# Deformable convolution sampled from a table of projected rows in place of gathered pixels that are turned and multiplied

## The chip, the cores and the metric

The kernel runs on one core of one Trainium2 chip. The time is the device time of one execution in microseconds: 3223.96 us in the median of three runs (3218.06 to 3226.09). All tensors are float32.

## The reference, cut to what matters

For each of 8 images of 128 channels and 56 x 56 pixels: a group norm, a 3 x 3 convolution that gives 18 offsets a pixel, nine samples a pixel at the shifted places, and a product of the samples with nine 128 x 128 matrices. Then causal attention over the 3136 pixels as tokens, and a feed-forward layer in which each of 64 experts picks 8 tokens.

```
offset = conv(x, offset_w) + offset_b                  # x: group norm of the input
p  = p0 + tap + offset;  q = floor(p)                  # per pixel and tap, clipped to the padded image
g_lt = (1 - (py - qlt_y)) * trunc(1 - (px - qlt_x))    # 0 unless px is a whole number
g_rb = (1 - (qrb_y - py)) * trunc(1 - (qrb_x - px))
g_lb = (1 - (py - qlt_y)) * (1 - (qrb_x - px))
g_rt = (1 - (qrb_y - py)) * (1 - (px - qlt_x))
x_off = g_lt*x[qlt_y,qlt_x] + g_rb*x[qrb_y,qrb_x] + g_lb*x[qlt_y,qrb_x] + g_rt*x[qrb_y,qlt_x]
y = x + sum over taps of conv_w[tap] @ x_off[tap]      # stride-3 conv over the nine samples
t = y as tokens;  t += attention(layernorm(t));  t += experts(layernorm(t))
```

Because of the truncation at most two of the four neighbours of a sample have a weight that isn't zero, so a sample is `wa * first + wb * second`.

## The kernel before

An image is 25 tiles of 128 tokens; the 200 tiles of all images are the steps of one long loop (`for step in range(END)`), written out for each engine, and semaphores tie the engines together. The order on an engine is the order of the program text; no planner reorders it. In step `s` several tiles are in work at once: the convolution of tile `s`, the attention scores of tile `s - 6` (`LAG_S`), the weighted sum of tile `s - 7` (`LAG_V`), its end and the expert's layer norm for tile `s - 8` (`LAG_T`). Work that comes once per image (statistics, offsets, keys, values, queries, gate logits) is in the table `MISC`, by step of the image and by place in the step: "E" early, "F" before the first transpose of probabilities, "M" in the first inner round, "L" last. All of it shares one PSUM bank, `bank_misc`.

The convolution before, per tile:

- SP writes, once an image, a table in DRAM (`load_table`, L357): each row of 1 KB holds the two neighbours of one sample, from the raw input, with its channels. Images alternate between two tables. The part for the next image is cut into pieces of steps 2, 6, 7, 11 and 15.
- POOL gathers nine times 128 rows of 1 KB (L461) into `g`, a ring of five tiles. It may fill a slot when TensorE has turned the samples of five steps ago.
- ACT scales the first half of each row by `wa` (`scale_first`, L484), DVE adds `wb` times the second half (`add_second`, L707). This runs one step ahead (tile `step + 1`).
- TensorE turns the nine sample tiles and one tile of weights `u` (`turn_samples`, L960 and L963), ACT copies them out of PSUM times the group norm's scale (`keep_samples`, L490), TensorE multiplies by nine matrices and adds the norm's shift (`products`, L971 and L975) into `bank_conv`, DVE adds this to the token tile `t1` (L805) and takes the statistics for the layer norm.
- `shift` (L885, L506) is the product of the norm's shift with the nine matrices, once an image.

The banks `bank_r`, three of them, are shared by the turned samples and the turned probabilities (`ring_order`). Masked scores go through `bank_s` (two banks) to DVE (L717), the exponential is ACT's (L564) and opened step `v + 7` of its tile.

Before step 0 the offsets of image 0 are computed in seven chunks of eight rows (L892, turned at L897), the indices follow on DVE (L653 to L698), then the first gather. After step 215 a second part (experts, output) begins; the change doesn't touch it.

## Time and profile before

| | us |
|---|---|
| median of three runs | 3223.96 |
| the profiled execution, its time | 3224.32 |
| its span | 3222.5 |
| TensorE matmuls busy | 2879.5 (89%) |
| DVE busy | 1898.4 (59%) |
| ACT busy | 1828.7 (57%) |
| POOL busy | 1765.1 (55%) |
| gathers on the DMA engines | 25.9% of 16 engines |
| queue of SP on the DMA engines | 15.7% of 16 engines |

Shares are of the whole span, which has three parts of different kinds: a start up to the first sum of a tile at 105.9 us, the loop, and the second part of some 350 us. A share is read in the stretch that it belongs to. POOL's issue gap between two gathers doesn't count as busy.

### The profile page before, as it was taken

To read this page: it belongs to the slowest core of one execution; us is meant where nothing else is said; L and a number is where in the kernel's file an instruction comes from. 1 tells how busy PE (TensorE), PEld (TensorE's weight loads), DVE (VectorE), ACT (ScalarE), POOL (GpSimd) and SP (SyncE) were. 2 spreads that over 40 slices of the span, in tenths; PEclk is the share of its full clock that TensorE was granted. 3 is DMA by queue.
4 is the path that set the end of the run, shared out by engine and by line. 5 is a ranking of instruction groups with operands and counts; after the bars stand their busy time and mean duration, and the time that the engine had idled before them with its cause. 6 is when DMAs were issued, how large, how long until landed. Compare 5 with 4: busy or idle time off the path is not lost. (4 is left out here: it accounts for less than half of the span.)

```text
span 3222.5 us, 53916 instructions
## 1 busy us (share of the span) xinstructions
PE 2879.5 (89%) x19490; PEld 2193.0 (68%) x19490; DVE 1898.4 (59%) x7142; ACT 1828.7 (57%) x4004; POOL 1765.1 (55%) x1815
## 2 busy tenths in 40 slices
PE   4498999999999999999999999999999998999455
PEld 2466776777777776777767777777777776776332
DVE  1456664766576665766487656766476657654224
ACT  1355665666566666666566656666566666654120
POOL 1777764775467645765377545765477557700000
PEclk9699999999999999999999999999999999999677
DMA  5634333543355334633255234633354224300697
GB/s 148 201 111 129 115 111 108 147 134 90 89 148 155 94 92 115 174 106 100 82 149 152 87 93 117 174 106 95 103 138 126 85 86 113 113 4 8 219 341 281
DMA packets 265861, 405.97 MB, mean 126 GB/s; under 512 B 44681, under 2 KB 175977, under 8 KB 265083
## 3 DMA queue, kind: packets, MB, share of 16 engines
q0 software_dynamic: 86400, 236.04, 25.9%
q1 hardware_dynamic: 175323, 153.11, 15.7%
q10 hardware_dynamic: 3872, 13.37, 1.0%
q8 instruction: 155, 2.54, 0.3%
q14 instruction: 111, 0.91, 0.1%
HBM read 368.42 MB, written 85.35 MB: 141 GB/s over the span
## 5 line engine op out<-in xcount | busy, mean ns | idle before, releaser
L461 POOL DMA_INDIRECT g<-pair_table,idx x1800 | 1752.9, 974 | 1054.2 <-issue 524.3
L1007 PE MATMUL bank_o<-vals,prob_t 128*128 128x128 f32 x5200 | 699.4, 280 | 50.0 <-ACT prob_t L497 48.5
L497 ACT ACTIVATE prob_t<-bank_r 128x512 f32<-128x512 f32 (+3 forms) x728 | 395.0, 547 | 603.3 <-PE bank_r L994 597.7
L717 DVE CUSTOM_DVE_ANT_0 prob<-bank_s,mask 128x512 f32<-128x512 f32 (+3 forms) x728 | 453.9, 631 | 461.4 <-PE bank_s L985 458.4
L1007 PEld LDWEIGHTS bank_o<-vals,prob_t 128*128 128x128 f32 x5200 | 635.8, 193 | 83.7 <-ACT prob_t L497 73.2
L985 PE MATMUL bank_s<-keys,qt 128*128 128x512 f32 (+3 forms) x1456 | 662.5, 560 | 17.5 <-DVE cmax L717 17.5
L484 ACT ACTIVATE g<-g,wa 128x128 f32<-128x128 f32 x1800 | 564.3, 390 | 72.5 <-DMA g<-pair_table,idx 72.4
L707 DVE SCALAR_TENSOR_TENSOR g<-g,wb 128x128 f32<-128x128 f32 x1800 | 502.3, 346 | 113.4 <-ACT g L484 112.6
L971 PEld LDWEIGHTS bank_conv<-convw_t,smp_t 128*128 128x128 f32 x3600 | 455.4, 198 | 97.9 <-ACT smp_t L490 56.8
L971 PE MATMUL bank_conv<-convw_t,smp_t 128*128 128x128 f32 x3600 | 492.1, 284 | 32.3 <-ACT smp_t L490 32.2
L994 PE MATMUL bank_r<-ident,prob 128*128 128x128 f32 x2600 | 415.9, 278 | 1.8 <-ACT prob L564 1.8
L994 PEld LDWEIGHTS bank_r<-ident,prob 128*128 128x128 f32 x2600 | 308.1, 143 | 117.2 <-issue 89.0
L985 PEld LDWEIGHTS bank_s<-keys,qt 128*128 128x128 f32 x1456 | 234.6, 192 | 204.6 <-DVE cmax L717 123.2
L564 ACT ACTIVATE prob<-prob,nmax 128x128 f32<-128x128 f32 (+24 forms) x200 | 334.9, 1675 | 11.6 <-DVE nmax L818 11.0
L490 ACT ACTIVATE smp_t<-bank_r,rs 128x384 f32<-128x384 f32 (+1 forms) x600 | 326.0, 613 | 10.4 <-PE bank_r L960 6.0
L960 PE MATMUL bank_r<-ident,g 128*128 128x128 f32 x1800 | 254.0, 284 | 60.8 <-DVE g L707 60.7
L960 PEld LDWEIGHTS bank_r<-ident,g 128*128 128x128 f32 x1800 | 209.0, 145 | 94.0 <-DVE g L707 85.0
L805 DVE TENSOR_TENSOR t<-bank_conv,t 128x128 f32<-128x128 f32 x200 | 57.8, 289 | 304.2 <-PE bank_conv L975 303.5
L892 PE MATMUL bank_misc<-xpad,offw_t 128*32 128x448 f32 x1008 | 140.6, 557 | 8.0 <-DVE pos L729 5.6
L765 DVE SCALAR_TENSOR_TENSOR t<-bank_o,inv_total,t 128x128 f32<-128x128 f32 x200 | 70.2, 351 | 70.9 <-PE bank_o L1007 32.9
L1116 POOL MEMSET pooled_t<- 128x2048 f32 x1 | 1.8, 1804 | 195.4 <-POOLq L220 195.4
L975 PE MATMUL bank_conv<-shift,smp_t 9*128 9x128 f32 x400 | 97.0, 322 | 0.0
(155 smaller groups left out, 2325.5 us busy)
## 6 DMA issues: line engine op xcount, KB each, us to landing
pair_table<-in_dram SPq DMA_DIRECT2D x224, 224.0 KB
g<-pair_table,idx POOLq DMA_INDIRECT x1800
w1s<-in_dram SPq DMA_DIRECT2D x16, 1024.0 KB, 7.4
w2s<-in_dram SPq DMA_DIRECT2D x16, 1024.0 KB, 11.1
xpad<-in_dram SPq DMA_DIRECT2D x8, 1568.0 KB, 15.8
t<-in_dram SPq DMA_DIRECT2D x48, 256.0 KB, 4.2
t_dram<-t SPq DMA_DIRECT2D x48, 256.0 KB
stage<-t_dram SPq DMA_DIRECT2D x8, 832.0 KB, 7.4
```

Of the source, the lines that this page charges most:

```text
L461: pool.indirect_dma_start(g[t % RING][:, n, :], None, pair_table[b % 2], bass.IndirectOffsetOnAxis(ap=idx[:, b % 2, i * TAPS + n:i * TAPS ...
L484: last = act.activation(first, first, ACT.Copy, scale=wa[:, b % 2, i * TAPS + n:i * TAPS + n + 1])
L490: act.activation(smp_t[p][:], ring_bank(("smp", t, p))[:, 0:(3 if p < PIECES - 1 else 4) * P], ACT.Copy, scale=rs[:, b % 2:b % 2 + 1]).the ...
L497: act.activation(prob_t[q % 2][:, 0:w], ring_bank(("prob", t, c))[:, 0:w], ACT.Copy)\
L564: act.activation(row, row, ACT.Exp, bias=nmax[r][:, 0:1], accum_out=total[r][:, 0:1])\
L707: last = dve.scalar_tensor_tensor(first, g[t % RING][:, n, C:], wb[:, b % 2, i * TAPS + n:i * TAPS + n + 1], first, ALU.mult, ALU.add)
L717: dve.tensor_tensor_reduce(prob_at(t, k0, w), bank_s[q % 2][:, 0:w], m, 1.0, NEG, ALU.add, ALU.max, cmax[t % 2][:, c:c + 1]).then_inc(scor ...
L960: last = pe.transpose(bank[:, n * P:(n + 1) * P], g[step % RING][:, 3 * p + n, 0:C], ident[:])
L971: pe.matmul(conv_ps, smp_t[p][:, n * P:(n + 1) * P], convw_t[:, 3 * p + n, :], start=(p == 0 and n == 0), stop=False)
L985: pe.matmul(bank_s[q % 2][:, 0:w], qt[k % 2][:, at:at + P], key_chunk(tb, k0, w), start=True, stop=True).then_inc(scored, 1)
L994: last = pe.transpose(ring_bank(use)[:, n * P:(n + 1) * P], prob_at(v, k0 + n * P, P), ident[:])
L1007: last = pe.matmul(attn_ps, prob_t[q % 2][:, n * P:(n + 1) * P], vals[:, slot(tb, at), :], start=(at == 0), stop=(at == ti))
```

## The change

The product with the nine matrices is moved ahead of the sampling: a sample is linear in the pixels, so the pixels can be multiplied first. TensorE multiplies two padded rows of the normalised image (padded to 64 a row, so 128 pixels, a "row tile") by the nine matrices in three pieces of 384 columns (`project_rows`). ACT copies the pieces out (`keep_rows`, three buffers `rows_out`), and SP stores each row tile twice (`store_rows`) to a table with one plane for each tap, in which a cell holds a pixel and the pixel below it, 1 KB as before. 28 row tiles make an image. POOL gathers as before, nine times 128 rows of 1 KB a tile, now of products. ACT scales and DVE adds as before, now for tile `step` in place of `step + 1`. What was turned and multiplied on TensorE is a sum over nine taps on DVE.

Also: `bank_conv` becomes a fourth `bank_r`; the zero border is part of the projected rows but for four rows of cells; `u`, `shift` and the second half of the index work go; the exponential of a tile moves from the start of a step to the end of the one before; in the steady loop the row tiles of the next image lie in steps 5 to 21 (two a step, one in steps 7 to 12), and the gathers of the next image wait until all are stored. Image 0 has its 28 row tiles before step 0: two per chunk of offsets, then the other 14.

```diff
+XW = 64
+BLOCK = 2 * XW
+PLANE = HP * BLOCK
+ROW_TILES = H // 2
+ROW_BUFS = 3
+ROW_STEPS = [s for s in range(5, 22) for _ in range(1 if 7 <= s <= 12 else 2)]
-TABLE_STEPS, LOAD_STEP = (2, 6, 7, 11, 15), 15
+LOAD_STEP = 22
...
 SP:
+            def store_rows(k, n):
+                at = ROW_TILES * k + n
+                after(rows_ev, PIECES * (at + 1))
+                for j, y in ((0, 1 + 2 * n), (1, 2 * n)):
+                    sp.dma_start(cells[k % 2][y * XW:(y + 2) * XW, j], rows_out[at % ROW_BUFS][:])                      .then_inc(rows_stored[at % ROW_BUFS], 16)
...
 POOL:
                 after(indexed, b + 1)
-                after(table_in[b % 2], 16 * 4 * (H // TABLE_ROWS) * (b // 2 + 1))
-                after(smp_tp, PIECES * (t - RING + 1))
+                for r in range(ROW_BUFS):
+                    after(rows_stored[r], 32 * len(range(r, ROW_TILES * (b + 1), ROW_BUFS)))
+                after(t1_done, t - RING + 1)
...
 ACT:
-            def keep_samples(t, p):
-                b = t // TILES
-                after(smp_tp, PIECES * t + p + 1)
-                act.activation(smp_t[p][:], ring_bank(("smp", t, p))[:, 0:(3 if p < PIECES - 1 else 4) * P], ACT.Copy,
-                               scale=rs[:, b % 2:b % 2 + 1]).then_inc(smp_ev, 1)
+            def keep_rows(k, n):
+                at = ROW_TILES * k + n
+                after(rows_stored[at % ROW_BUFS], 32 * (at // ROW_BUFS))
+                for p in range(PIECES):
+                    after(rows_mm, PIECES * at + p + 1)
+                    act.activation(rows_out[at % ROW_BUFS][:, 3 * p:3 * p + 3, :],
+                                   ring_bank(("rows", k, n, p))[:, 0:3 * P]
+                                   .rearrange("x (t c) -> x t c", t=3), ACT.Copy).then_inc(rows_ev, 1)
...
 DVE, last in a step:
+                    after(sampled, PIECES * (step + 1))
+                    taps = g[step % RING][:, :, 0:C]
+                    link(dve.tensor_tensor(taps[:, 0:4], taps[:, 0:4], taps[:, 4:8], ALU.add))
+                    link(dve.tensor_tensor(taps[:, 0:2], taps[:, 0:2], taps[:, 2:4], ALU.add))
+                    after(xt_in[k % T1_GROUPS], 16 * (k // T1_GROUPS + 1))
+                    dve.tensor_tensor(row, taps[:, 8], row, ALU.add)
+                    link(dve.tensor_tensor(taps[:, 0], taps[:, 0], taps[:, 1], ALU.add))
+                    dve.tensor_tensor(row, taps[:, 0], row, ALU.add).then_inc(t1_done, 1)
...
 TensorE:
+            def project_rows(k, n):
+                after(normalised, k + 1)
+                at = (1 + 2 * n) * XW
+                for p in range(PIECES):
+                    free_ring(("rows", k, n, p))
+                    pe.matmul(ring_bank(("rows", k, n, p))[:, 0:3 * P], xpad[:, at:at + 2 * XW],
+                              convw_t[:, 3 * p:3 * p + 3, :].rearrange("c t o -> c (t o)"), start=True, stop=True)\
+                      .then_inc(rows_mm, 1)
...
+            fill_misc(("gstat", 0, 0))
+            for c in range(OFF_CHUNKS):
+                for n in range(2 * c, 2 * c + 2):
+                    project_rows(0, n)
+                fill_misc(("chunk", 0, c))
+                if c % 2 or c == OFF_CHUNKS - 1:
+                    fill_misc(("turn", 0, c // 2))
+            for n in range(2 * OFF_CHUNKS, ROW_TILES):
+                project_rows(0, n)
```

TensorE in step 17 of an image, before. `bank_s` are scores, `bank_r<-ident,prob` turned probabilities, `bank_o` the weighted sum, L907 the values.

```order
L960 MATMUL bank_r<-ident,g 128x128 x9
L963 MATMUL bank_r<-ident,u 128x128
L985 MATMUL bank_s<-keys,qt 128x512 x3
L907 MATMUL bank_misc<-wv_t,keys 128x128 x4
L971 MATMUL bank_conv<-convw_t,smp_t 128x128 x6
L994 MATMUL bank_r<-ident,prob 128x128 x4
L971 MATMUL bank_conv<-convw_t,smp_t 128x128 x3
L975 MATMUL bank_conv<-shift,smp_t 128x128
L994 MATMUL bank_r<-ident,prob 128x128 x4
L1007 MATMUL bank_o<-vals,prob_t 128x128 x4
```

And the same step after the change.

```order
L963 MATMUL bank_s<-keys,qt 128x512 x3
L902 MATMUL bank_misc<-wv_t,keys 128x128 x4
L872 MATMUL bank_r<-convw_t,xpad 128x384 x3
L972 MATMUL bank_r<-ident,prob 128x128 x8
L985 MATMUL bank_o<-vals,prob_t 128x128 x4
L906 MATMUL bank_misc<-keys,wqk 128x512
L972 MATMUL bank_r<-ident,prob 128x128 x3
L985 MATMUL bank_o<-vals,prob_t 128x128 x7
L872 MATMUL bank_r<-convw_t,xpad 128x384 x3
```

Ten transposes and ten products went; two row tiles came, one ahead of the turned probabilities and one at the step's end.

DVE in step 17, before: from the masked scores (L717) to the start of the next step (L762).

```order
L717 ISA prob,cmax<-bank_s,mask 128x512
L717 ISA cmax 128x1
L805 TENSOR_TENSOR t<-bank_conv,t 128x128
L807 BN_STATS bn_a<-t 128x6
L808 BN_AGGR mv_a<-bn_a 128x2
L818 TENSOR_REDUCE nmax<-cmax 128x1
L707 SCALAR_TENSOR_TENSOR g<-g,wb 128x128 x9
L681 SCALAR_TENSOR_TENSOR u<-prob,wa 128x225
L681 SCALAR_TENSOR_TENSOR u<-prob,u 128x225
L688 TENSOR_TENSOR prob<-prob 128x25x9
L681 SCALAR_TENSOR_TENSOR u<-prob,u 128x225 x2
L762 RECIPROCAL inv_total<-total 128x1
```

DVE in the same step after the change.

```order
L708 ISA prob,cmax<-bank_s,mask 128x512
L708 ISA cmax 128x1
L796 TENSOR_REDUCE nmax<-cmax 128x1
L698 SCALAR_TENSOR_TENSOR g<-g,wb 128x128 x9
L805 TENSOR_TENSOR g<-g 128x4x128
L806 TENSOR_TENSOR g<-g 128x2x128
L808 TENSOR_TENSOR t<-g,t 128x128
L809 TENSOR_TENSOR g<-g 128x128
L810 TENSOR_TENSOR t<-g,t 128x128
L812 BN_STATS bn_a<-t 128x6
L813 BN_AGGR mv_a<-bn_a 128x2
L686 SCALAR_TENSOR_TENSOR prob<-prob 128x25x9
```

The sum for the token tile moved from before the nine additions to behind them, and is five operations instead of one.

## Rows read from the trace of the kernel before

**Rows 1.** Busy us (instructions) of each engine by stretch, clock, DMA share.

```profile
106.00:420.00 314.00, 267.24 (x1685) 204.62 (x1685) 182.73 (x723) 179.05 (x423) 238.76 (x248) 0.91 0.44 130
1484.00:1840.00 356.00, 340.00 (x2309) 261.73 (x2309) 229.09 (x873) 223.68 (x491) 219.48 (x226) 0.99 0.42 118
1484.00:1575.00 91.00, 87.13 (x571) 67.68 (x571) 51.74 (x200) 56.45 (x108) 46.34 (x49) 0.98 0.31 92
1575.00:1616.00 41.00, 38.15 (x276) 30.14 (x275) 16.68 (x75) 22.15 (x50) 12.85 (x14) 0.96 0.37 105
1616.00:1680.00 64.00, 59.66 (x444) 43.46 (x443) 53.94 (x180) 42.82 (x107) 49.43 (x48) 1.00 0.59 153
1680.00:1796.00 116.00, 111.06 (x731) 85.77 (x730) 77.12 (x296) 73.09 (x168) 84.24 (x88) 1.00 0.47 133
1796.00:1840.00 44.00, 44.00 (x295) 34.68 (x295) 29.61 (x124) 29.17 (x60) 26.63 (x29) 1.00 0.33 96
2552.00:2874.00 322.00, 305.33 (x2010) 239.88 (x2011) 202.68 (x780) 207.30 (x461) 171.72 (x176) 0.97 0.30 85
2874.00:3222.00 348.00, 228.84 (x1716) 158.30 (x1713) 118.33 (x344) 84.47 (x139) 2.73 (x3) 0.81 0.53 197
```

**Rows 2.** Two of the gathers in order of time: start us, us.

```profile
94.48 0.95 POOL L461 DMA_INDIRECT g<-pair_table,idx  x1 [0.30 <-issue]
95.73 0.95 POOL L461 DMA_INDIRECT g<-pair_table,idx  x1 [0.30 <-issue]
```

**Rows 3.** TensorE's matmuls over one step of image 5, in order of time.

```profile
1999.34 1.15 PE L960 MATMUL bank_r<-ident,g 128*128 128x128 f32 x9
...
2000.43 1.25 PE L985 MATMUL bank_s<-keys,qt 128*128 128x512 f32 x4
...
2001.51 1.50 PE L971 MATMUL bank_conv<-convw_t,smp_t 128*128 128x128 f32 x12
...
2002.85 0.60 PE L994 MATMUL bank_r<-ident,prob 128*128 128x128 f32 x4
...
2003.29 0.83 PE L971 MATMUL bank_conv<-convw_t,smp_t 128*128 128x128 f32 x6
...
2004.47 1.16 PE L1007 MATMUL bank_o<-vals,prob_t 128*128 128x128 f32 x8
```

**Rows 4.** Groups by line and shape: busy us, mean ns, idle before.

```profile
L885 PE MATMUL bank_misc<-convw_t,nb 128*9 128x128 f32 x144 | 22.5, 326 | 3.1 <-DVE nb L639 3.1
...
L985 PE MATMUL bank_s<-keys,qt 128*128 128x384 f32 x96 | 41.7, 517 | 0.0
...
L805 DVE TENSOR_TENSOR t<-bank_conv,t 128x128 f32<-128x128 f32 x200 | 57.8, 289 | 304.2 <-PE bank_conv L975 303.5
...
L660 DVE TENSOR_TENSOR prob<-prob,pos 128x450 f32<-128x450 f32 x8 | 4.9, 616 | 0.0
...
L681 DVE SCALAR_TENSOR_TENSOR u<-prob,u 128x225 f32<-128x225 f32 x24 | 9.5, 397 | 0.8
...
L490 ACT ACTIVATE smp_t<-bank_r,rs 128x384 f32<-128x384 f32 x400 | 209.0, 573 | 6.2 <-PE bank_r L960 6.0
```

**Rows 5.** The start of the program, in order of time.

```profile
37.15 3.00 ACT L474 ACTIVATE xpad<-xpad,nb,rs 128x3136 f32<-128x3136 f32 x1 [3.64 <-DVE nb L639]
...
81.60 1.09 POOL L461 DMA_INDIRECT g<-pair_table,idx  x1 [71.65 <-DVE idx L676]
```

**Rows 6.** SP's queue in 38:73, 73.6:78.2, 80:135: packets, MB, share; one landing.

```profile
q1 hardware_dynamic: 11666, 5.86, 55.6%
...
q1 hardware_dynamic: 2037, 1.02, 75.5%
t<-in_dram SPq DMA_DIRECT2D x4, 256.0 KB, 4.7
...
q1 hardware_dynamic: 12294, 7.55, 50.2%
```

**Rows 7.** The highest DMA share of a stretch, columns as in rows 1.

```profile
80.00:100.00 20.00, 0.72 (x3) 0.50 (x3) 5.92 (x17) 2.67 (x9) 14.13 (x15) 0.50 0.89 233
```

More of the change, by code:

```diff
@@ L91, in misc_order @@
 def misc_order():
[L93 removed]
+    order = [("gstat", 0, 0)]
     for c in range(OFF_CHUNKS):
@@ L99, in misc_order @@
         for place in "EFML":
-            order += [u for u in misc_at(step, place) if u[0] not in ("gstat", "shift", "chunk", "turn") or u[1] > 0]
+            order += [u for u in misc_at(step, place) if u[0] not in ("gstat", "chunk", "turn") or u[1] > 0]
     return order
@@ L587, in _ @@
                     if early and pieces:
-                        scale_first(step + 1, pieces.pop(0))
+                        scale_first(step, pieces.pop(0))
                 for p in pieces:
-                    scale_first(step + 1, p)
+                    scale_first(step, p)
+                for k, n in rows[1:]:
+                    keep_rows(k, n)
                 for use in misc_at(step, "L"):
@@ L594, in _ @@
                     normalise(b + 1)
+                t = step - LAG_S
+                if 0 <= t < ALL:
+                    r = t % 2
+                    after(max_done, t + 1)
+                    after(t2_done, t - 1)
+                    row = prob_at(t, 0, (t % TILES + 1) * P)
+                    act.activation(row, row, ACT.Exp, bias=nmax[r][:, 0:1], accum_out=total[r][:, 0:1])\
+                       .then_inc(exp_done, 1)
         @block.vector
@@ L881, in fill_misc @@
                     last = pe.matmul(bank_misc[:, 0:2], group[:], mv_x[:], start=True, stop=True)
-                elif what == "shift":
-                    after(affine_done, b + 1)
-                    for k in range(TAPS):
-                        last = pe.matmul(bank_misc[0:TAPS, 0:P], nb[:, TAPS - 1 - k:2 * TAPS - 1 - k],
-                                         convw_t[:, k, :], start=(k == 0), stop=(k == TAPS - 1))
                 elif what == "chunk":
                     after(normalised, b + 1)
-                    rows = xpad[:].rearrange("p (y x) -> p y x", x=WP)
+                    rows = xpad[:].rearrange("p (y x) -> p y x", x=XW)
                     for k in range(TAPS):
```

282 lines of the change are left out of this document (107 added, 175 removed), and 2 rows, old and new, of the table MISC.

## The prediction

> **What bounds the kernel now.** I read the table of stretches first [rows 1]. Of image 4's 356 us TensorE's matmuls fill 340.0, against 229.1 for DVE, 223.7 for ACT and 219.5 for POOL, and DMA stands at a share of 0.42. So TensorE sets the pace of every image from the second on, at full clock (0.99). POOL's figure hides a floor: its gathers start 1.25 us apart while it waits for nothing but issue [rows 2], nine make 11.25 us a step and 25 steps 281 us, so POOL has some 70 us an image to spare, no more. Within the image the stretches differ, and the sum below goes by them: steps 0 to 4 (91 us, TensorE 87.1), 5 and 6 (41, 38.2), 7 to 12 (64 us, TensorE 59.7 and DVE already 53.9), 13 to 21 (116, 111.1) and 22 to 24 (44, 44.0). Image 0 takes 314 us with TensorE at 267, close to POOL's floor. The last 348 us, the second part, are untouched and stay.
>
> **What TensorE loses and gets.** I take the time from start to start, since busy times of pipelined matmuls overlap. In a step of image 5 [rows 3] the ten transposes of samples run from 1999.34 to the scores at 2000.43 (1.09 us), six products from 2001.51 to 2002.85 (1.34), three products and the shift term from 2003.29 to 2004.47 (1.18): 3.6 us a step, 90 an image. The nine shift matmuls go too, 22.5 us over 8 images [rows 4], 2.8 each. Added are 84 matmuls of 384 columns an image. No such product stands in the trace. The scores in rows 3 take 1.08 us for 640 columns (2000.43 to 2001.51), so 384 cost 0.65; the busy time of a 384-column score is 0.87 (41.7 us over 48 pairs) [rows 4]. That is 1.95 us a row tile by the one and 2.6 by the other. I take 2.0, since the waiting engine behind it sees starts and not ends: 56 us an image. Net TensorE gives back about 37 us an image of 25 steps.
>
> **What DVE gets.** Per step one sum from PSUM (289 ns) [rows 4] becomes five between SBUF tiles of 512, 256 and three times 128 columns. A sum of 450 columns takes 616 ns, one of 225 columns 397 [rows 4], so about 0.97 ns a column and 0.18 fixed: 0.68 + 0.43 + 3 x 0.29 = 1.98, an addition of 1.7 us a step, 42 an image. The index work falls from 16 to 13 operations of 0.4 us, one us an image. This work stands last in DVE's row of a step, behind the nine additions and ahead of the next step's first masked scores; TensorE has two score banks and waits for those. Where DVE is nearly full (steps 7 to 12) nothing hides it.
>
> **What ACT gets.** 75 evictions of samples an image go and 84 of 384 columns at 573 ns [rows 4] come; to within 3 us the same, and ACT has over 100 us to spare. The exponential now ends a step instead of opening the next, and in step 4 it stands behind the normalisation of 3.0 us [rows 5], which row tiles at step 5 wait for too: 3 us an image.
>
> **What DMA gets.** Each row tile is stored twice, 1152 pieces of 512 B each, so 28 x 2304 = 64,512 pieces an image in place of 12,544. A queue of 512 B packets alone costs 26.7 ns of one engine each (35 us x 16 x 0.556 over 11,666) and, for the loads of tokens, 27.3 (4.6 x 16 x 0.755 over 2,037) [rows 6]. Beside gathers it is 35.9 (55 x 16 x 0.502 over 12,294) [rows 6]. The trace has no such store from SBUF. I take 27.3, of the loads that use SBUF and come nearest to all 16 engines: 110 us an image if they are full; the high end is 145. In the steady part the stores lie in steps 5 to 21. In steps 13 to 21 there are 18 tiles: 41,472 x 27.3 / 16 = 71 us, and beside them what is there now, 0.47 x 116 = 54.5 [rows 1], less 4.5 for six old table pieces and 3 for an image load that moves to step 22: 47. Together 118 us for a stretch in which TensorE needs 111 - 9 x 3.6 + 18 x 2.0 = 115 and POOL 101. So there DMA is level with TensorE.
>
> The Trainium skill, "DMA: Bandwidth & Descriptors", section "Anatomy of one DMA", puts a transfer issued by GpSimd at about 2.0 us fixed plus its bytes over 436 GB/s; by that a store of 576 KB would be 3.35 us, and 56 one after another 188 us an image rather than 110. Four loads of 256 KB, whose landing is 4.7 us in the median, ran at a share of 0.755 within 4.6 us [rows 6], so here queued transfers share the fixed part, and I do not add it.
>
> **Prologue.** Today the first gather starts at 81.6 us [rows 5], when the indices are ready. Now it must wait for the whole table of image 0, whose rows need the normalised image (37.15 + 3.0) [rows 5]. The first tile is out at about 43; with DMA full the table ends at 43 + 110 + 2.5 = 156. TensorE has 28 x 2.0 + 7 groups of offsets (about 3 us each) = 77 us at full clock, but stands for DMA between tiles and fell to 0.50 where it was idle [rows 7]; at half clock it would need about 155. I take 167 for the first gather, 85 later than now; ends +75 and +110.
>
> **Sum.** Steady image: steps 0 to 4: 87.1 - 18 = 69, with the gap of today and DVE's heavy steps 1 and 3: 74. Steps 5 and 6: 38.2 - 7.2 - 2.8 + 8 = 36, gap 2, normalisation 3: 41. Steps 7 to 12: DVE 53.9 + 10.2 = 64, POOL 67.5, TensorE 50: 67. Steps 13 to 21: DMA 118, TensorE 115: 120. Steps 22 to 24: TensorE 33, DVE 29.6 + 5.1 = 35: 37. That is 339 against 355.4 (images 1 to 6 lie between the first sums at 420.3 and 2552.4), so 6 x -16.4 = -98. Image 0: TensorE gets cheaper, POOL's 281 stays: 300, -14. Image 7 has no rows to make: TensorE 305 - 90 = 215, POOL 281 with its start-up: -37. With +85 the sum is -64: 3224.3 - 64 = **3160 us**. The profiled execution stands 0.4 us above the median of the runs, so nothing is to be corrected.
>
> **Rivals.** *Balanced engines overlap cleanly.* Each stretch takes its largest busy time: 69 + 38 + 64.5 + 115 + 34.5 = 321 an image, prologue +75, images 0 and 7 -14 and -45: -190, 3034 us. For it: today's gap is under 5% of an image. Against: it was one engine then, and now DVE, POOL, DMA and TensorE lie within a few per cent of each other, all in order.
>
> *DMA takes over (slower).* The place is steps 13 to 21. At 35.9 ns a piece [rows 6] the stores are 93 us, with 47 beside them 140, and at the highest share seen, 0.89 [rows 7], 157 us; ACT then waits for one of three row buffers and TensorE behind it. Images 1 to 6 take 376 (+124), image 0 +23, the prologue +109, image 7 -37: 3443 us. It decides from 131 us for that stretch on, where gains and prologue cancel. For it: the one stretch with table pieces beside gathers shows this price. Against: those pieces went DRAM to DRAM at a share that alone stopped at 0.556, and that looks like fewer engines doing it, while the token loads reached 0.755.
>
> *The gain goes into new waits.* At a step's start TensorE had 1.09 us of transposes and 1.34 of products ahead of the first transpose of probabilities, which waits for the exponential; both covers go, and a row tile of 2.0 stands there in 17 of 25 steps only. If each step loses 0.6 us of it and DVE's tail costs as much again now and then, an image is 353 and the end is where it was with the prologue's 85 and image 7's gain: +34 - 14 = about 3240; without the second loss 3224. I put it at 3224.
>
> **Numbers.** Chances: forecast 0.44 (its own range 3100 to 3220), clean overlap 0.17, DMA 0.24 (3260 to 3480), new waits 0.15. About 0.3%, 10 us, is what a measurement of this kernel can tell from no change. Faster: 0.40 + 0.17 + 0.04 = 0.61. Same: 0.03 + 0.06 = 0.09. Slower: 0.01 + 0.05 + 0.24 = 0.30. The range 3020 to 3330 leaves out about 0.07 of the clean overlap and 0.12 of the DMA case.
>
> **What would show it.** Right: first gather near 167; a row tile's three matmuls near 2.0 us; DVE busy up by about 330 us to 2230; store packets near 27 ns in the prologue; DMA share 0.9 or more in steps 13 to 21; POOL waiting for stored rows at step 22. Wrong: ACT waiting long for row buffers (DMA case), transposes of probabilities waiting on the exponential (new waits), packets well over 30 ns with the queue alone, or steady images over 350 us.

## The result and the profile after

The changed kernel is slower: 3509.87 us in the median of eight runs (3499.32 to 3517.05) against 3227.09 (3218.06 to 3231.97) on the same chip, a ratio of 1.0873 (95%: 1.0855 to 1.0891). Forecast were 3160 us and a range up to 3330. The profiled execution has a span of 3492.7 us at a mean clock of 0.909, 270.2 more than before; its time, 3494.55 us, lies 15 us below the median, so the stretches here show 270 of the 283 us between the medians. By stretches of the program, cut at the last addition into the first token tile of an image:

| | before | after | difference | forecast |
|---|---|---|---|---|
| up to the first sum of a tile | 105.9 | 182.8 | +77 | +85 |
| image 0 | 314.4 | 332.2 | +18 | -14 |
| images 1 to 6, each | 355.4 | 389.7 | +34.3 | -16.4 |
| images 1 to 6 together | 2132 | 2338 | +206 | -98 |
| from image 7's start to the end | 670.1 | 639.5 | -30.6 | -37 |

So the prologue and the last image came out nearly as forecast, and images 1 to 6 went the other way. The page's first part and its groups, first of engines (busy, share, instructions), then lines (busy us, mean ns, idle before and by whom it ended):

```profile
PE 2738.2 (78%) x14690; PEld 1800.0 (52%) x14690; DVE 2214.6 (63%) x7910; ACT 1817.1 (52%) x4068; POOL 1768.4 (51%) x1813
...
L963 PE MATMUL bank_s<-keys,qt 128*128 128x512 f32 (+3 forms) x1456 | 705.2, 587 | 239.4 <-DVE cmax L708 228.4
...
L494 ACT ACTIVATE rows_out<-bank_r 128x384 f32<-128x384 f32 x672 | 324.4, 491 | 488.3 <-PE bank_r L872 441.4
L872 PE MATMUL bank_r<-convw_t,xpad 128*128 128x384 f32 x1344 | 494.7, 507 | 23.6 <-ACT rows_out L494 16.7
...
L805 DVE TENSOR_TENSOR g<-g 128x512 f32<-128x512 f32 x200 | 138.4, 692 | 4.6
...
L806 DVE TENSOR_TENSOR g<-g 128x256 f32<-128x256 f32 x200 | 85.0, 425 | 6.8
```

DVE is busy for 2214.6 us (forecast 2230). The five sums take 692, 425, 294, 284 and 292 ns, 1.99 us as forecast. TensorE's busy time did fall, by 141 us, and yet the program got longer: the first line says who made it stand, its scores waiting for DVE's `cmax` in 228 us. ACT's copies of row tiles waited for TensorE and not for the stores.

The stretches of image 4 after the change follow (columns as in [rows 1]), the whole image first. They are cut where the end of tile `s - 8` begins on DVE, at a step's start. [rows 1], by which the forecast went, is cut at the sums of the tiles, which stood in the middle of a step before and stand at its end now. So the lengths before are given in both cuts, and what the forecast is held against is its change of a stretch.

```profile
1684.00:2073.00 389.00, 326.21 (x1707) 215.61 (x1706) 268.86 (x968) 222.25 (x500) 218.47 (x225) 0.93 0.62 176
1667.90:1759.40 91.50, 73.55 (x400) 53.48 (x400) 61.44 (x232) 44.19 (x92) 50.40 (x54) 0.89 0.28 84
1759.40:1798.80 39.40, 35.56 (x228) 24.52 (x227) 19.08 (x75) 25.88 (x49) 17.04 (x19) 1.00 0.55 164
1798.80:1880.00 81.20, 65.06 (x313) 35.77 (x312) 66.23 (x217) 44.72 (x114) 57.23 (x56) 0.85 0.72 211
1880.00:2015.20 135.20, 118.00 (x579) 77.87 (x577) 90.41 (x328) 83.80 (x196) 66.91 (x71) 0.97 0.79 225
2015.20:2057.10 41.90, 34.20 (x194) 23.98 (x193) 31.87 (x125) 23.86 (x51) 26.95 (x29) 0.96 0.63 164
```

| steps | 0-4 | 5-6 | 7-12 | 13-21 | 22-24 | image |
|---|---|---|---|---|---|---|
| before, cut as in [rows 1] | 91 | 41 | 64 | 116 | 44 | 356 |
| forecast, same cut | 74 | 41 | 67 | 120 | 37 | 339 |
| forecast change | -17 | 0 | +3 | +4 | -7 | -17 |
| before, cut at the steps' starts | 84.6 | 48.0 | 66.7 | 114.6 | 41.9 | 355.8 |
| after, same cut | 91.5 | 39.4 | 81.2 | 135.2 | 41.9 | 389.2 |
| measured change | +6.9 | -8.6 | +14.5 | +20.6 | 0 | +33.4 |

No engine is full in any of the long stretches. Over the image TensorE is busy for 326 of 389 us, DVE for 269, POOL for 218 and the DMA share is 0.62. In steps 0 to 4, where no row tile is made and hardly anything stored (DMA 0.28), TensorE is busy for 73.6 of 91.5 us. An engine's load does not explain such a stretch; the waits between the engines are looked at next.

The waits in image 4 (total us, times, longest), first before, then after:

```profile
PEld bank_s L985 <- DVE cmax L717: 16.0, 17, 1.6
...
PE bank_o L1007 <- ACT prob_t L497: 4.0, 6, 1.1
...
PE bank_s L985 <- DVE cmax L717: 2.7, 5, 0.8
```

```profile
PEld bank_s L963 <- DVE cmax L708: 44.0, 17, 5.3
DVE g L698 <- ACT g L485: 32.4, 18, 5.5
PE bank_s L963 <- DVE cmax L708: 30.1, 14, 4.5
...
PEld bank_o L985 <- ACT prob_t L502: 26.7, 33, 2.1
...
PE bank_o L985 <- ACT prob_t L502: 16.8, 26, 1.8
```

TensorE's wait for a bank of scores grew from 2.7 us with none over 0.8 to 30.1 with one of 4.5; its wait for the turned probabilities from 4.0 to 16.8. How one of them comes about is seen between steps 2 and 3 of image 4, in order of time on DVE and TensorE (start, us, engine):

```profile
1713.65 0.42 DVE L708 CUSTOM_DVE_ANT_0 prob<-bank_s,mask 128x256 f32<-128x256 f32 x1 [0.28 <-PE bank_s L963]
...
1714.00 1.66 DVE L698 SCALAR_TENSOR_TENSOR g<-g,wb 128x128 f32<-128x128 f32 x6
1715.58 0.15 DVE L796 TENSOR_REDUCE nmax<-cmax 128x1 f32<-128x6 f32 x1
1715.70 0.69 DVE L805 TENSOR_TENSOR g<-g 128x512 f32<-128x512 f32 x1
...
1716.45 1.88 PE L963 MATMUL bank_s<-keys,qt 128*128 128x512 f32 x4
...
1717.41 0.29 DVE L810 TENSOR_TENSOR t<-g,t 128x128 f32<-128x128 f32 x1
1717.74 0.29 DVE L812 BATCH_NORM_STATS2 bn_a<-t 128x6 f32<-128x128 f32 x1
1718.17 1.84 DVE L628 BATCH_NORM_STATS2 bn_x<-xpad 128x6 f32<-128x512 f32 x3
...
1720.77 0.35 DVE L752 SCALAR_TENSOR_TENSOR t<-bank_o,inv_total,t 128x128 f32<-128x128 f32 x1
...
1721.59 0.66 DVE L708 CUSTOM_DVE_ANT_0 prob<-bank_s,mask 128x512 f32<-128x512 f32 x1
...
1722.31 2.07 PE L963 MATMUL bank_s<-keys,qt 128*128 128x512 f32 x2 [3.98 <-DVE cmax L708]
```

TensorE begins the new step's scores at 1716.45, fills both banks and stands. DVE masked the old step's last scores at 1713.65 and has, in order, six additions of samples, the maximum, the sum (1715.70 to 1717.70) and its statistics, the image's statistics (L628) and the end of tile `s - 8` (L752); it masks the first new scores at 1721.59, and TensorE goes on at 1722.31 after 3.98 us. I call what DVE has to do between the last masked scores of a step and the first of the next its **tail**; here it is 7.5 us. The same place in the kernel before:

```profile
1522.30 0.42 DVE L717 CUSTOM_DVE_ANT_0 prob<-bank_s,mask 128x256 f32<-128x256 f32 x1 [0.27 <-PE bank_s L985]
...
1525.09 1.15 PE L960 MATMUL bank_r<-ident,g 128*128 128x128 f32 x9
...
1526.18 1.88 PE L985 MATMUL bank_s<-keys,qt 128*128 128x512 f32 x4
...
1527.57 0.66 DVE L717 CUSTOM_DVE_ANT_0 prob<-bank_s,mask 128x512 f32<-128x512 f32 x1
...
1528.29 1.12 PE L985 MATMUL bank_s<-keys,qt 128*128 128x512 f32 x2 [0.23 <-DVE cmax L717]
```

The tail was 4.9 us there (1522.72 to 1527.57), the image's statistics included; the single sum stood elsewhere in these steps. TensorE had ten transposes, 1.09 us in all, ahead of its scores, and waited 0.23 us. So of the 3.75 us by which the wait grew here, some 2.6 are the longer tail (the five sums and their statistics) and 1.1 the transposes that are gone. The wait has a second price, in the windows before and behind it:

```profile
1717.50:1722.30 4.80, 0.83 (x2) 0.00 (x0) 4.56 (x15) 2.37 (x2) 3.41 (x4) 0.98 0.23 67
1722.30:1727.00 4.70, 3.92 (x7) 1.07 (x8) 1.26 (x4) 0.68 (x1) 3.48 (x5) 0.66 0.33 101
1727.00:1740.00 13.00, 11.83 (x77) 8.92 (x77) 7.53 (x29) 8.71 (x17) 2.56 (x3) 1.00 0.10 30
```

Behind the wait the granted clock falls to 0.66, that is partly at 1.2 GHz, and is back at 1.00 (2.4 GHz) from 1727 on. Two score matmuls take 2.07 us there, where the four before the wait took 1.88. The Trainium skill, "TensorE: Matmul & The Clock Gate", Part 1, says the same in general: throttled is the default and activity releases it; at this place the trace agrees: the clock is lower behind the wait and full again further on.

### The profile page after: what moved, and what is told of

It reads as the page before. It is cut to its first block and busy times, and to the rows that moved or that the text cites. A ratio compares the mean times of both kernels' runs of the same rounds, so it can differ in the third digit from the quotient of the medians.

```text
span 3492.7 us, 45429 instructions
## 1 busy us (share of the span) xinstructions
PE 2738.2 (78%) x14690; PEld 1800.0 (52%) x14690; DVE 2214.6 (63%) x7910; ACT 1817.1 (52%) x4068; POOL 1768.4 (51%) x1813
## 5 line engine op out<-in xcount | busy, mean ns | idle before, releaser
L463 POOL DMA_INDIRECT g<-tap_table,idx x1800 | 1756.6, 976 | 1346.3 <-issue 554.7
L963 PE MATMUL bank_s<-keys,qt 128*128 128x512 f32 (+3 forms) x1456 | 705.2, 587 | 239.4 <-DVE cmax L708 228.4
L985 PE MATMUL bank_o<-vals,prob_t 128*128 128x128 f32 x5200 | 753.4, 292 | 172.7 <-ACT prob_t L502 151.3
L985 PEld LDWEIGHTS bank_o<-vals,prob_t 128*128 128x128 f32 x5200 | 668.6, 201 | 253.5 <-ACT prob_t L502 227.4
L494 ACT ACTIVATE rows_out<-bank_r 128x384 f32<-128x384 f32 x672 | 324.4, 491 | 488.3 <-PE bank_r L872 441.4
L872 PE MATMUL bank_r<-convw_t,xpad 128*128 128x384 f32 x1344 | 494.7, 507 | 23.6 <-ACT rows_out L494 16.7
L872 PEld LDWEIGHTS bank_r<-convw_t,xpad 128*128 128x128 f32 x1344 | 249.7, 197 | 195.9 <-issue 47.2
L805 DVE TENSOR_TENSOR g<-g 128x512 f32<-128x512 f32 x200 | 138.4, 692 | 4.6
L887 PEld LDWEIGHTS bank_misc<-xpad,offw_t 128*32 128x32 f32 x1008 | 41.0, 125 | 115.6 <-issue 89.0
L806 DVE TENSOR_TENSOR g<-g 128x256 f32<-128x256 f32 x200 | 85.0, 425 | 6.8
L752 DVE SCALAR_TENSOR_TENSOR t<-bank_o,inv_total,t 128x128 f32<-128x128 f32 x200 | 70.2, 351 | 26.8 <-PE bank_o L985 11.1
```

Source lines behind the costliest of these rows:

```text
L463: pool.indirect_dma_start(g[t % RING][:, n, :], None, tap_table[b % 2], bass.IndirectOffsetOnAxis(ap=idx[:, b % 2, i * TAPS + n:i * TAPS + ...
L494: act.activation(rows_out[at % ROW_BUFS][:, 3 * p:3 * p + 3, :], ring_bank(("rows", k, n, p))[:, 0:3 * P] .rearrange("x (t c) -> x t c", t ...
L872: pe.matmul(ring_bank(("rows", k, n, p))[:, 0:3 * P], xpad[:, at:at + 2 * XW], convw_t[:, 3 * p:3 * p + 3, :].rearrange("c t o -> c (t o)" ...
L887: last = pe.matmul(bank_misc[q * OFF_COLS:(q + 1) * OFF_COLS, 0:OFF_W] .rearrange("o (y x) -> o y x", x=W), offw_t[:, k, :], rows[:, y:y + ...
L963: pe.matmul(bank_s[q % 2][:, 0:w], qt[k % 2][:, at:at + P], key_chunk(tb, k0, w), start=True, stop=True).then_inc(scored, 1)
L985: last = pe.matmul(attn_ps, prob_t[q % 2][:, n * P:(n + 1) * P], vals[:, slot(tb, at), :], start=(at == 0), stop=(at == ti))
```

## Experiments

Theory A: the sum in DVE's tail is the cause. Rivals: B, the stores and their DMA time; C, the new place of the exponential; D, the loss of TensorE's cover (the transposes and products ahead of the turned probabilities, which is work that filled a wait); E, DVE's larger load wherever it stands. The ratios are to the kernel before, measured beside each version; its medians there lie between 3223.8 and 3228.8 us, so a difference of a few us between two versions is not told from none.

### The sum behind the first scores of the next step

```diff
 # DVE
-                if step < ALL:            # last in the step
-                    ... five sums and statistics of tile step
 ...
+                # behind the first three keep_scores(ts, c) of the next step
+                n = step - 1
+                if 0 <= n < ALL:
+                    sum_taps(n)           # the same instructions, tile step - 1
```

> The changed kernel (3510 us) with one edit: the sum over nine taps of a tile, the layer norm's statistics behind it included, is done by DVE in the next step, behind the first three masked scores instead of ahead of them. Same work. Theory 1 (DVE's row of sums at a step's end keeps TensorE waiting for its two score banks, and the clock falls with it): the waits of scores for DVE (228 us on the matmuls, 339 on the weight loads) fall to under a third, an image of 390 us falls by 20 to 35, the time to 3290 to 3390. Theory 2 (the stores to the table and ACT's row buffers hold the step): no more than 1% changes, 3475 to 3510. Theory 3 (TensorE lost the work that covered the exponential): the same, 3475 to 3510.

Measured: 3279.24 us, ratio 1.0161 (1.0136 to 1.0186), 231 less than after the change, with the same instructions, and 11 below the range expected of theory A. Image 4 takes 358 us, waits of the image and its window:

```profile
PEld bank_o L989 <- ACT prob_t L502: 28.8, 34, 2.1
...
PEld bank_s L967 <- DVE cmax L708: 21.9, 18, 2.9
...
PE bank_o L989 <- ACT prob_t L502: 20.2, 31, 1.8
...
PE bank_s L967 <- DVE cmax L708: 8.4, 7, 2.0
```

```profile
1586.00:1943.00 357.00, 315.09 (x1704) 207.11 (x1703) 267.52 (x968) 221.72 (x499) 222.48 (x224) 0.96 0.67 192
```

TensorE's wait for scores falls from 30.1 to 8.4 us, that of its weight loads from 44.0 to 21.9 (half, where under a third was expected); DVE is as busy as before the edit (267.5 against 268.9). So E falls as the main cause: it is the place and not the load. TensorE's busy time falls by 11 us an image too, for the same matmuls, and the clock rises from 0.93 to 0.96.

### Scaling and adding one tile ahead again

```diff
 # ACT and DVE: scale_first and add_second of tile step + 1, as in the kernel before;
 # DVE: the sum of tile step where bank_conv was added before
-                pieces = list(range(PIECES)) if step < ALL else []
+                if step < ALL:
+                    sum_taps(step)
+                pieces = list(range(PIECES)) if step + 1 < ALL else []
 ...
-                        add_second(step, pieces.pop(0))
+                        add_second(step + 1, pieces.pop(0))
```

> The changed kernel with scaling and adding taken one step ahead again (tile step + 1) and the sum of a tile where the single sum from PSUM stood in the kernel before, behind early scores and layer norm work. Same work. Theory 1 (place of DVE's work): as the sum one step later, 3290 to 3390, and a few us an image better or worse by the ring's lead. Theory 2 (stores) and theory 3 (cover of the exponential): 3475 to 3510.

Measured: 3285.63 us, ratio 1.0178 (1.0155 to 1.0202). Another way to get the sum out of the tail, and within 7 us the same result; again a little below the range expected.

### One addition in place of five

```diff
-                    link(dve.tensor_tensor(taps[:, 0:4], taps[:, 0:4], taps[:, 4:8], ALU.add))
-                    link(dve.tensor_tensor(taps[:, 0:2], taps[:, 0:2], taps[:, 2:4], ALU.add))
-                    dve.tensor_tensor(row, taps[:, 8], row, ALU.add)
-                    link(dve.tensor_tensor(taps[:, 0], taps[:, 0], taps[:, 1], ALU.add))
                     dve.tensor_tensor(row, taps[:, 0], row, ALU.add).then_inc(t1_done, 1)
```

> The changed kernel in which only one of the nine taps is added to the token tile: one sum of 128 columns in place of five operations, at the same place; the other eight taps are left out. DVE's work at a step's end is 1.7 us less. Theory 1 in the form that the amount matters as much as the place: 200 x 1.7 us off the chain where it is on the path, 3200 to 3350. If only the place matters and the chain is held by the rest of the tail (additions, statistics, extras): 3400 or more. Theory 2 (stores): 3480 to 3510.

Measured: 3272.15 us, ratio 1.0144 (1.0123 to 1.0165). Four operations go (the kernel leaves eight taps out), 692 + 425 + 294 + 284 = 1.70 us a step, 339 us over 200 steps; 238 us come back, 0.70 for each us. To take the work away is worth no more than to move it (231).

### No stores in images 2 to 7

```diff
+                    if k < 2:
                         sp.dma_start(cells[k % 2][...], rows_out[at % ROW_BUFS][:]) ...
 ...                       # ACT and POOL no longer wait for the stores that are left out
```

> The changed kernel that stores row tiles to the table for images 0 and 1 only; images 2 to 7 gather what lies there, so their samples are of older images, all else is computed as before. It takes 387,000 pieces of 512 B off the DMA engines. Theory 1 (place of DVE's sums): images 2 to 7 keep 380 us or more, 3440 to 3510 in all. Theory 2 (stores): an image falls to 350 or less, 3280 or less in all. Theory 3 (cover of the exponential): as theory 1.

Measured: 3505.51 us, ratio 1.0866 (1.0846 to 1.0887). Image 4's window and SP's queue in it (packets, MB, share):

```profile
1703.00:2092.00 389.00, 324.40 (x1707) 212.48 (x1706) 268.98 (x968) 222.11 (x499) 219.09 (x225) 0.93 0.33 91
...
q1 hardware_dynamic: 4953, 5.69, 5.9%
```

The DMA share halves (0.62 to 0.33), and image 4 is 389.1 us against 389.2 with the stores; steps 13 to 21 are 132.9 against 135.2, steps 22 to 24 44.6 against 41.9. So B falls as the cause of the loss. Whether the stores would bound steps 13 to 21 without the tail is not shown by this run.

### The exponential back at the next step's start

```diff
-                t = step - LAG_S      # end of the step
+                t = v                 # start of the next
                 ... act.activation(row, row, ACT.Exp, ...)
```

> The changed kernel (3510 us) with the exponential of a tile back at the start of the next step, ahead of the row tiles' evictions; nothing else moved. Theory 1 (place of DVE's sums) explains the loss alone: within 15 us of 3510. Theory 3 (the move of the exponential took TensorE's cover): an image falls by 8 us or more, 3450 or less. If the move to the step's end was a help, since the exponential is then ready sooner: 3520 to 3600.

Measured: 3508.54 us, ratio 1.0878 (1.0859 to 1.0897); image 4 is 389.1 us, and its two waits are the same too (30.1 and 16.8 us). C falls: beside such a tail the move neither costs nor gives anything. What it does without the tail was not run.

### A row tile as cover ahead of the weighted sum

On the version with the later sum. The last row tile of a step is put between the first turned chunk of probabilities and the first weighted sum, on TensorE and ACT and in the order of the ring of banks.

```diff
 # TensorE
-                if rows:
-                    project_rows(*rows[0])
+                for k, n in rows[:-1]:
+                    project_rows(k, n)
                 ... turn_prob(0)
+                for k, n in rows[-1:]:
+                    project_rows(k, n)
 ...
-                for k, n in rows[1:]:
-                    project_rows(k, n)     # end of the step
```

> The kernel with the sum one step later (3279 us) in which the last row tile of a step stands between the first transpose of probabilities and the first weighted sum, where three of the old products stood; a step with two row tiles has the other at its start, none is left at the end. Same work. Theory 4 (what is left of the loss is TensorE waiting for ACT's copy of turned probabilities, because products that filled this wait are gone: 162 us on the matmuls, 231 on the weight loads): these waits fall by a third or more in steps 5 to 21, an image from 358 to 350 or less, 3235 or less in all. If the fillers don't matter, since the wait only moves: 3265 to 3295.

Measured: 3232.07 us, ratio 1.002 (1.0009 to 1.0031), 47 less than without it. Waits of image 4, in which 20.2 us of waiting for ACT were before the edit:

```profile
PE bank_o L990 <- ACT prob_t L503: 12.0, 15, 2.2
PE bank_s L968 <- DVE cmax L709: 11.6, 12, 2.0
```

So D holds too, as a second and smaller term: an image falls from 357.8 to 351.5 us, by 6.3. All of it is in steps 7 to 12 (78.4 to 71.8), where there is one row tile a step. TensorE's wait for scores rises by 3 us meanwhile (8.4 to 11.6).

### The same on the changed kernel with its sum in the tail

> The changed kernel (3510 us) with the last row tile of a step between the first transpose of probabilities and the first weighted sum, and the sum over taps left where the change has it. Theory 1 (DVE's place is the first cause, the missing filler a second one): the filler gives at most the 47 us that it gave on the other kernel, 3450 to 3510. If the two share one wait and the filler alone cures it: 3300 or less.

(The edit is the one just shown, on the changed kernel.) Measured: 3612.36 us, ratio 1.122 (1.1184 to 1.1257): 102 slower than without it, which no theory had forecast. Waits of image 4:

```profile
DVE g L699 <- ACT g L486: 45.3, 17, 7.8
...
PE bank_s L964 <- DVE cmax L709: 44.1, 16, 4.5
```

ACT copies the row tile ahead of its scaling of samples; DVE's additions wait for the scaling (45.3 us in place of 32.4), the sum stands behind the additions, and TensorE's wait for scores grows from 30.1 to 44.1. I read it as the tail becoming longer at its other end; of this reading the waits are shown, the link between them is argued. The 13.5 us that image 4 gains over 389.2 come with steps 13 to 21 (135.2 to 149.4), where two row tiles are made a step; the times from the last masked scores to the next first ones grow there by 6 us in sum, so the reading covers a part.

### What the same 1.7 us are worth once they are hidden

The version with the later sum, with one addition in place of five (edit as above).

> The kernel with the sum one step later (3279 us) in which only one of nine taps is added, as one operation of 128 columns; the other eight taps are left out. Theory 1 as the first run of it puts it (the place cost 231 us): most of the amount is now hidden, 3240 to 3279. If the amount of DVE work still lies on the path wherever it stands: 200 x 1.7 us x a half or more, 3110 or less.

Measured: 3200.42 us, ratio 0.9922 (0.9905 to 0.9939), 79 less than with all five, and between the two ranges expected. The same 339 us of DVE work are thus worth 238 in the tail (0.70 per us) and 79 behind the first scores (0.23). It also bounds what a cheaper sum at that place could bring, on this version.

### One reduction in place of four additions

On the version with the row tile as cover.

```diff
-                link(dve.tensor_tensor(taps[:, 0:4], ...)); link(dve.tensor_tensor(taps[:, 0:2], ...))
+                total9 = g[n % RING][:, 0, C:]
+                link(dve.tensor_reduce(total9, taps.rearrange("p t c -> p c t"), AXX, ALU.add))
...
-                dve.tensor_tensor(row, taps[:, 8], row, ALU.add)
-                link(dve.tensor_tensor(taps[:, 0], taps[:, 0], taps[:, 1], ALU.add))
-                dve.tensor_tensor(row, taps[:, 0], row, ALU.add).then_inc(t1_done, 1)
+                dve.tensor_tensor(row, total9, row, ALU.add).then_inc(t1_done, 1)
```

> The kernel with the sum one step later and the last row tile behind the first transpose of probabilities (3232 us), in which the nine taps are summed by one reduction over a turned view (1152 elements read) and one addition, in place of five additions. A reduction of 3136 elements takes 3.40 us in the trace of before, so this one should take about 1.25, and the two 1.55 against 2.0. If DVE's amount of work counts on the path at the half that leaving eight taps out showed (79 us for 1.7 us a step, so 46 us per us): 3212 us. If the turned view reads slowly (twice 1.25 or more): 3260 or more.

Measured: 3257.59 us, ratio 1.01 (1.008 to 1.012), 26 slower than the four additions that it replaces, and 2 below the range expected for a view that reads slowly:

```profile
L737 DVE TENSOR_REDUCE g<-g 128x128 f32<-128x1152 f32 x200 | 428.1, 2141 | 0.1
```

1152 elements in the turned view take 2.14 us, more than the 1.70 of the four operations it replaces.

### Image 0: all row tiles behind the offsets

On the version with the later sum.

```diff
             for c in range(OFF_CHUNKS):
-                for n in range(2 * c, 2 * c + 2):
-                    project_rows(0, n)
                 fill_misc(("chunk", 0, c))
...
-            for n in range(2 * OFF_CHUNKS, ROW_TILES):
+            for n in range(ROW_TILES):
                 project_rows(0, n)
```

> The kernel with the sum one step later (3279 us) in which image 0's 28 row tiles come all after the seven chunks of offsets, not two per chunk. Theory 5 (the prologue is bound by the stores to the table, 110 us of DMA that can start with the first row tile): the first gather moves from 165 us to 190 or later, the time rises by 25 to 40 us, 3304 to 3320. If TensorE bounds the prologue instead: within 10 us of 3279, as the sum of its work stays.

Measured: 3309.07 us, ratio 1.0257 (1.0235 to 1.0278), 30 slower; the first sum of a tile is at 215.5 us in place of 182.6. The part of the change that gives each chunk of offsets two row tiles does what it says and is worth 30 us.

### The first scores ahead of the end of tile s - 8

On the version with the later sum and the cover.

```diff
 # DVE
+                for c in range(min(chunks_in(ts), 2)):
+                    keep_scores(ts, c)
                 if 0 <= t < ALL:
                     ... the end of tile s - 8
-                for c in range(min(chunks_in(ts), 3)):
-                    keep_scores(ts, c)
+                if chunks_in(ts) >= 3:
+                    keep_scores(ts, 2)
```

> The kernel with the sum one step later and the last row tile behind the first transpose of probabilities (3232 us), in which DVE takes the first two masked scores of a step ahead of the end of tile s - 8 (reciprocal, weighted end, statistics: about 1.2 us) and the third behind it. Same work. Theory 1 (whatever DVE does between the last score of a step and the first scores of the next holds TensorE): the waits of scores for DVE (26 us on the weight loads of an image) fall by a third, an image by 3 to 8 us, 3175 to 3215. If the next weighted sum then waits for the bank that the end of tile s - 8 reads, the gain is gone: 3225 to 3250.

Measured: **3184.36 us** (3182.35 to 3192.29), ratio 0.9882 (0.986 to 0.9904): faster than both kernels. Image 4 and its two waits:

```profile
1515.10:1859.90 344.80, 307.74 (x1707) 204.81 (x1706) 265.91 (x971) 221.29 (x500) 226.11 (x226) 0.98 0.68 199
```

```profile
PE bank_o L992 <- ACT prob_t L503: 13.0, 15, 2.2
PE bank_s L970 <- DVE cmax L709: 6.2, 7, 1.2
```

By stretches the image is 73.0, 38.8, 76.2, 122.6 and 34.3 us, which is -12, -9, +10, +8 and -8 against before, where the forecast had -17, 0, +3, +4 and -7. The image is 6 us above the forecast as a whole; its parts lie between 9 us below and 7 above it. Steps 13 to 21:

```profile
1703.20:1825.80 122.60, 111.74 (x572) 74.19 (x571) 89.31 (x328) 83.74 (x197) 76.11 (x79) 1.00 0.95 272
```

With the waits of TensorE mostly gone the DMA engines are at a share of 0.95 there with stores and gathers together, 116 us of work, close to the 118 of the forecast, and TensorE is busy for 111.7 of 122.6 us. The stores that cost nothing beside the long tail are next to the bound in this version; no run leaves them out here.

### Both of them

> Both edits of this call together on the same kernel (3232 us). If each gives what its first theory says: 3160 to 3195. If the reduction reads slowly: above 3232.

(The reduction and the first scores ahead.) Measured: 3206.77 us, ratio 0.9945 (0.9928 to 0.9963). That is between the two ranges expected: the reduction costs 22 us here and 26 above, and the first scores ahead bring more than it costs.

### Scores first in the changed kernel alone, and in the kernel before

Two things were still open: what the rest of the tail is worth without the later sum, and how much of 3184 us is owed to the projection and how much to the order. The edit is that of "The first scores ahead of the end of tile s - 8", alone; in the kernel before one wait of DVE for its own index work comes with it.

> The changed kernel (3510 us) with that edit alone, the sum over taps left at the end of a step. Theory 1: the end of tile s - 8 is 1.2 us of the 2.6 + 1.2 us that stand between the last score of a step and the first of the next, so about a third to a half of what moving the sum gave (231 us): 3390 to 3450. If only the sum's own place matters: 3490 to 3520.

Measured: 3394.06 us, ratio 1.052 (1.0497 to 1.0542), 116 less than the changed kernel; an image falls from 389.2 to 375.3. The end of tile `s - 8` was in the same tail as the sum.

> The kernel before (3227 us) with one edit: DVE takes the first two masked scores of a step ahead of the end of tile s - 8, the third behind it (one wait on DVE's own last index operation comes with it, once an image). Same work. Theory 1 (the order gives back waits of TensorE for DVE, and in the kernel before there are few, 16 us an image on the weight loads): 3205 to 3230. If the order helps whatever the kernel, as it did where the sum stood one step later (48 us): 3175 to 3190, and the projected table has then given nothing.

Measured: 3198.11 us, ratio 0.9904 (0.9886 to 0.9923), between the two theories: 7 below the range of the first, 8 above that of the second; an image falls from 355.8 to 351.5. The kernel before had a tail too, of which its waits for `cmax` (2.7 and 16.0 us an image) were the sign. So of the best version's 1.2% this one edit on the old kernel brings 1.0%. Against it the best version has 78 us more of prologue (183.4 against 105.8) and 5 more of image 0, and gets back 42 in images 1 to 6 (2068.3 against 2110.7) and 56 from image 7's start to the end (613.8 against 669.5), where it has no rows to make: 15 us in all, in two profiled executions. The intervals of the two ratios overlap, so whether the projection is worth anything by itself isn't settled.

| steps | 0-4 | 5-6 | 7-12 | 13-21 | 22-24 | image |
|---|---|---|---|---|---|---|
| after | 91.5 | 39.4 | 81.2 | 135.2 | 41.9 | 389.2 |
| scores first | 84.3 | 40.9 | 82.1 | 129.2 | 38.8 | 375.3 |
| later sum | 75.4 | 40.5 | 78.4 | 126.8 | 36.7 | 357.8 |
| later sum, cover | 75.6 | 40.3 | 71.8 | 127.7 | 36.1 | 351.5 |
| later sum, cover, scores first | 73.0 | 38.8 | 76.2 | 122.6 | 34.3 | 344.8 |

## Why the prediction was wrong

**The step that failed** is the sum of the steady image (339 us), in its term for DVE's new work. The part on DVE said where this work stands: last in the step, "behind the nine additions and ahead of the next step's first masked scores; TensorE has two score banks and waits for those". It then charged it by DVE's busy time, and only where that came near the longest of a stretch: "Where DVE is nearly full (steps 7 to 12) nothing hides it", and 5 us in steps 22 to 24. That condition was wrong. A tail is paid in every step in which TensorE reaches its third chunk of scores before DVE has reached the first, however idle DVE is in the mean. In steps 0 to 4, with DVE busy for 61 of 91.5 us, the forecast change was -17 us and the measured one +7, 24 us short; in 13 to 21 it was 17 short; and in 7 to 12, where the work was charged as busy time, still 11. The run with the later sum shows the term: 231 us for the place alone. The rest of the tail, the end of tile `s - 8`, is worth 116 us beside the sum and 48 without it; the same edit is worth 29 in the kernel before. The first sentence quoted names the right wait; the sum then has nothing for it in steps 0 to 6 and 13 to 21, but for a us or so of "DVE's heavy steps 1 and 3", and gives no reason.

**What the clock added.** The forecast left TensorE 340 - 37 = 303 us of work an image. It was busy for 326 at a clock of 0.93, and for 308 at 0.98 in the best version with the same matmuls. By this estimate (the ends of matmuls in the trace are modelled) some 18 of the 44 us between 389 and 345 are work at the lower clock, and the other 26 are idle time. The forecast took full clock in the steady images, and had no term for what a wait costs behind it.

**The other terms of an image.** At full clock a row tile takes 1.93 to 2.04 us from its start to the next matmul's (forecast 2.0). The five sums are 1.99 us (1.98). The loss of TensorE's cover, put into the third rival at 0.6 us a step, is 6.3 us of image 4 by the run that gives it back, 0.25 a step. The 3 us for the normalisation in step 5 can't be told apart; steps 5 and 6 became 9 us shorter, where the forecast had no change, and why is not shown. Image 0, forecast at -14 since POOL would bound it, went +18. It takes 325.8 us with the later sum and 316.6 in the best version: with the tail gone it is level with before (314.4), and the gain expected there never came. From image 7's start to the end the -31 us lie near the forecast's -37 in part by luck: with the tail gone that stretch is 56 us shorter than before, so the forecast was too cautious there and the tail hid it.

**DMA.** In the prologue (43 to 154 us) SP's queue ran full:

```profile
43.00:154.00 111.00, 88.68 (x340) 43.33 (x338) 10.09 (x25) 41.82 (x90) 0.00 (x0) 0.90 1.01 277
```

```profile
q1 hardware_dynamic: 60805, 30.71, 101.2%
```

That is 111 x 16 x 1.012 / 60,805 = 29.6 ns of one engine for a piece of 512 B, between the 27.3 that I took from [rows 6] and the high end of 35.9. The first gather came at 164.5 us, forecast 167, against 81.6 before [rows 5]:

```profile
164.48 1.09 POOL L463 DMA_INDIRECT g<-tap_table,idx  x1 [154.90 <-DMA tap_table<-rows_out]
```

The pieces are those of 53 stores (60,805 / 1152), so 2.1 us each. By the rule of the Trainium skill, "DMA: Bandwidth & Descriptors", section "Anatomy of one DMA", that the prediction weighed (for transfers issued by GpSimd, 2.0 us fixed and the bytes over 436 GB/s), an estimate is 3.35 us for each, one after another, and 177 us in all. The trace shows these 53 in 111 us on SP's queue, so queued they do not each add a fixed part, as the prediction had it. In steps 13 to 21 the share was 0.79, 107 us of work and not the forecast's 118, and the run without stores changes these 135 us by 2. In the best version it is 0.95 of 122.6 us: there the forecast's floor of DMA is nearly reached.

**The rivals.** The DMA case (0.24) was refuted as the cause: the program was slower, as this rival had it, and the time of 3510 us lies beyond its 3260 to 3480, but ACT's copies of row tiles waited for stores only for 29 us in the whole program, and for TensorE for 441. The third rival (0.15) named both mechanisms that were found, the missing cover and DVE's tail, but gave the tail 16 us (3240 against 3224) where the runs show 231 for the sum's part alone: the place was right and the size was not. Of the signs of being wrong two were seen: steady images over 350 us, and turned probabilities waiting (4.0 to 16.8 us), though that second wait is the smaller one, and has to do with the missing cover (20.2 to 12.0 us with it, the sum being later) and not with the exponential's new place (unchanged by putting it back). Of the signs of being right, the first gather, the row tile, DVE's busy time and POOL's wait for stored rows all came true, and the DMA share of 0.9 did not: they speak of the terms and not of how these overlap.

What stays open: how much of the tail's price is idle time and how much clock in each stretch (no run separates them); how much of it would be gone if TensorE still had its transposes ahead of the scores (no run puts work there); why steps 7 to 12 stay at 76 us in the best version, with DVE busy for 66.5 of them and TensorE for 60.6 at a clock of 0.89; and whether the projection is worth its prologue when both kernels have the best order.

## What to carry to other kernels

When work moves between in-order engines, don't add up the busy times of a stretch; write down for each engine what stands between the last instruction that a neighbour needs in one step and the first in the next, and compare it with what the neighbour can do with the buffers it has (here two score banks). A us added there cost 0.70 us a step, and a us added behind the first scores of the next step 0.23, with the same load. An engine or queue that is no bound beside such waits can become one when they are gone, as the DMA queues nearly did here (0.79 to 0.95). And before a change that makes this stretch longer, try the reorder that makes it shorter: in the old kernel two masked scores taken ahead of other work were worth 1.0%, and the redesign with this and two more reorders 1.2%.

## What the runs showed of the hardware

- A reduction on DVE over a turned view (nine values 256 elements apart) took 2141 ns for 1152 elements, 1.86 ns each. The kernel's contiguous reduction of 3136 elements takes 3404 ns, 1.09 each (row of the kernel before, one shape):

```profile
L846 DVE TENSOR_REDUCE lmax<-logit 64x1 f32<-64x3136 f32 x8 | 27.2, 3404 | 1.6 <-ACT logit L530 1.6
```

- Stores from SBUF in pieces of 512 B ran at 277 GB/s with all 16 DMA engines full, 29.6 ns a piece, over 111 us.
- Where TensorE had stood for 4.0 us waiting for scores, the granted clock was 0.66 over the next 4.7 us, and 1.00 over the 13 us behind them, although it was 0.98 while it waited.
- To halve the DMA share of an image (0.62 to 0.33) changed its time by 0.1 us in 389, and TensorE's and DVE's busy times by under 2 us: beside the long tail the stores slow no other engine.
